# Product-key retrieval: raw logits with one shift at the end, five candidate strips, biased exponentials, and four gathered heads in the last group

## The chip, the cores and the metric

The kernel runs on one core of a Trainium2 chip. The time is that of the device in microseconds, the median of several runs. Engines are named as in the profile: PE (TensorE, matmul), DVE (VectorE), ACT (ScalarE), POOL (GpSimd) and SP (SyncE, which here only issues DMAs).

## The reference, cut to what matters

The network has four layers. The change touches one stage of the first one's second half: a retrieval of rows from a table by product keys. For each of 2304 tokens (18 tiles of 128) and each of 8 heads:

```python
q = (x @ Wq_pk).reshape(b, n, P, HEADS, DIM_KEY)          # P = 2 sides
sim = einsum('pbnhd,pkhd->pbnhk', q, pk_keys)             # 64 keys a side
scores, idx = top_k(sim, 16)                              # on each side
score = scores[0][..., :, None] + scores[1][..., None, :] # 16 x 16 sums
final_scores, pk_idx = top_k(score, 16)
kv_scores = softmax(final_scores)                         # 16 weights
k = einsum('bnhk,bnhkd->bnhd', kv_scores, keys_table[ind])
v = einsum('bnhk,bnhkd->bnhd', kv_scores, values_table[ind])
```

So every token and head needs the 16 best of 64 x 64 pairs of keys, a softmax over them, and the weighted sum of 16 table rows (a key and a value, 128 numbers together).

## The kernel before, in words

The whole stage is `dense_rows_stage`. What it makes (`kept`) is read by the attention stage behind it, once all of it is there.

Two ways lead to a head's rows. A **drawn head** (`DRAWN_HEADS`, three of eight) has its 16 rows gathered: VectorE works out row numbers, GpSimd issues 16 indirect DMAs (L978), ScalarE scales each row by its weight (`scale_drawn`, L1143), TensorE adds them up by 16 matmuls with the identity (`add_drawn`, L1034; each is two passes in the trace). A **dense head** (`DENSE_HEADS`, five of eight) weighs its whole table of 4096 rows, 128 rows at a time in 32 chunks. A chunk is a **turn** of the main loop:

- TensorE spreads the logits of the turn's keys and their marks out to 128 rows (`spread_chunk`, L1048 and L1049);
- ScalarE takes the exponential (L1209);
- VectorE sets to zero what isn't among the 16 and multiplies (L1389, `pk_W`), called weighing below;
- TensorE weighs the table's rows of two turns ago (`weigh_chunk`, L1059, two passes).

The next turn's spreading waits for the weighing of two turns ago. The 18 tiles lie in groups of 2, 4, 4, 4 and 4 (`GROUP_TILES`). A job is a dense head of a group: 5 x 5 = 25 jobs of 32 turns, 800 turns. In the first group a turn has 256 tokens, in the others 512.

While the turns of one group run, the tiles of the next are **chosen**: VectorE's `choose(t)`, a generator that yields after each **piece**. `PIECE_TURN` says at which of the tile's 36 turns (its **slot**, `slot_start`) each piece runs, right behind the weighing. A tile's pieces: the 16 best of 64 on both sides of 8 heads (pieces 0 to 19, by 8-element maxima, index searches and replacements, four to a piece); the sums of pairs that can be among the 16 best, in seven strips (`STRIPS`, 50 numbers in `cand`, L1273); the best 16 of these (pieces 22 to 25); peaks and shift (L1294, L1295); how deep each key of one side reaches (`depth`, L1301); then for each dense head a one-hot of both sides' keys (L1311) and its product with the depth (L1315), and for each drawn head the place of its 16 pairs (`at_place`, L1322), the row number at that place (`product` and its reduction, L1324 and L1329) and a cast (L1330). The sums of the exponentials (L1337), reciprocals and weights follow, and the logits less the maxima (L1349, L1351); at a group's end less the logarithm of the sums (L1358). The tiles of the first group are chosen before the first turn, with nothing beside them.

Around VectorE's pieces the other engines have work at fixed turns of a slot: the projection of the next tile and its similarities on TensorE at turns 19, 22 and 25 (`project`, `sims`), copied out by ScalarE a turn later (`copy_sims`); the marks of a dense head, 16 matmuls at `MARK_AT[h]`, three turns behind its one-hot; the exponential at `EXP_AT` (22); the logarithm at `LOG_AT` (33). A drawn head starts at `DRAW_AT + DRAW_STEP * j` of the slot behind its own: ScalarE scales four rows in each of four turns, TensorE adds them three turns later, four of 16 a turn. Both engines follow the order of the program, with semaphores between them. SP's queue loads tables, piles the parts of the logits (`pile`) and stores heads.

Two places where a wait is taken that the change touches:

```python
                        act.wait_ge(split, t - 1)        # copy_sims: the logits of t - 2 are taken
                    take_bank(5, sims_copied, 2 * t + side + 1)
                            if t >= 2:
                                dve.wait_ge(drawn_made, DRAWN_HEADS * (t - 2) + j + 1)
```

## Time and profile before

| | before |
|---|---|
| median of 3 runs | 3939.7 us (3937.59 to 3940.08) |
| the profiled execution | 3936.25 us, span 3934.4 us, 51410 instructions |
| PE busy over the span | 3150.2 us (80%) |
| DVE busy | 2544.5 us (65%) |
| ACT busy | 1360.2 us (35%) |
| POOL busy | 1221.1 us (31%) |
| weighing on DVE, L1389 | 800 instructions, 505.8 us |

The span is from the first to the last instruction. Shares of busy time are means over stages with different limits; the retrieval stage holds some 1600 us of the span. A matmul's end is modelled, so PE can look full where it isn't at its peak. A view of waits puts an engine's idle time down to what released it last; a wait for several things names the last one.

### The profile page before, as it was taken

How to read it: one execution, taken by the hardware profiler on the slowest of the kernel's cores; microseconds unless marked ns; L12 is line 12 of the kernel's file. 1: busy time of each engine (PE TensorE's matmuls, PEld its weight loads, DVE VectorE, ACT ScalarE, POOL GpSimd, SP SyncE). 2: the span in 40 equal slices, each digit the busy share in tenths (PEclk: the TensorE clock that was granted, in tenths of full speed). 3: DMA queues.
4: the chain of work that ended last, by engine and by line, in shares of the span. 5: the costliest groups of instructions: out<-in, count | busy, mean ns of one | idle time of the engine just before them, and what ended most of it. 6: DMA issues, size and time to landing. Idle time of an engine off the chain costs nothing. (4 is left out here: it accounts for less than half of the span.)

```text
span 3934.4 us, 51410 instructions
## 1 busy us (share of the span) xinstructions
PE 3150.2 (80%) x15226; PEld 1931.9 (49%) x15392; DVE 2544.5 (65%) x7294; ACT 1360.2 (35%) x2967; POOL 1221.1 (31%) x1221
## 2 busy tenths in 40 slices
PE   5546778998999999998999878677794734999787
PEld 4435654554555555544555554444573522444363
DVE  3487868997988897454666511355544468999812
ACT  3224444555555555542232310043333333000033
POOL 1067773664664666101000012140000001554400
PEclk8558989999999999999999878888896667999879
DMA  0113345444645464540000200000000004000000
GB/s 8 60 44 95 90 129 113 93 116 100 138 94 125 90 135 117 112 65 30 22 25 25 84 0 0 19 1 10 9 0 2 0 5 106 0 0 0 1 7 6
DMA packets 132982, 204.20 MB, mean 52 GB/s; under 512 B 41615, under 2 KB 101720, under 8 KB 129308
## 3 DMA queue, kind: packets, MB, share of 16 engines
q1 hardware_dynamic: 105115, 144.92, 16.4%
q0 software_dynamic: 27648, 56.68, 6.0%
q8 instruction: 99, 1.62, 0.2%
q14 instruction: 120, 0.98, 0.1%
HBM read 140.86 MB, written 10.03 MB: 38 GB/s over the span
## 5 line engine op out<-in xcount | busy, mean ns | idle before, releaser
L978 POOL DMA_INDIRECT pk_drawn<-in_rows,pk_row_of x864 | 879.3, 1018 | 555.5 <-issue 274.0
L1059 PE MATMUL psum<-pk_W,pk_kv 128*128 128x512 f32 (+1 forms) x1600 | 761.7, 558 | 1.9 <-issue 1.8
L1389 DVE SCALAR_TENSOR_TENSOR pk_W<-psum,pk_E 128x512 f32<-128x512 f32 (+1 forms) x800 | 505.8, 632 | 286.8 <-ACT pk_E L1209 272.0
L1209 ACT ACTIVATE pk_E<-psum 128x512 f32<-128x512 f32 (+1 forms) x800 | 442.0, 553 | 690.5 <-PE psum L1049 682.8
L3000 PE MATMUL psum<-tree_w,tree_x 128*128 128x512 bf16 x1692 | 382.4, 381 | 114.3 <-PEq L120 91.1
L1048 PE MATMUL psum<-pk_stack,pk_spread 128*128 128x512 bf16 (+1 forms) x710 | 257.4, 362 | 142.5 <-DVE pk_W L1389 127.5
L1059 PEld LDWEIGHTS psum<-pk_W,pk_kv 128*128 128x128 f32 x1600 | 296.8, 194 | 101.5 <-issue 7.3
L3000 PEld LDWEIGHTS psum<-tree_w,tree_x 128*128 (+1 forms) x1728 | 168.4, 99 | 314.6 <-issue 124.7
L3071 DVE COPY_PREDICATED leaf_acc<-leaf_path,psum 128x512 f32<-128x512 uint32 x468 | 310.9, 729 | 6.2 <-PE psum L3000 3.4
L1049 PE MATMUL psum<-pk_stack,pk_spread 128*128 128x512 bf16 (+1 forms) x800 | 290.4, 363 | 26.0 <-DMA pk_stack<-pk_parts 12.0
L1034 PEld LDWEIGHTS psum<-ident,pk_drawn 128*128 128x128 f32 x1728 | 243.9, 207 | 93.7 <-issue 85.9
L1143 ACT ACTIVATE pk_drawn<-pk_drawn,pk_weight 128x128 f32<-128x128 f32 x864 | 272.9, 391 | 35.1 <-DMA pk_drawn<-in_rows,pk_row_of 35.1
L1034 PE MATMUL psum<-ident,pk_drawn 128*128 128x128 f32 x1728 | 247.1, 291 | 19.8 <-ACT pk_drawn L1143 19.8
L1048 PEld LDWEIGHTS psum<-pk_stack,pk_spread 128*128 128x128 bf16 x800 | 79.2, 99 | 373.8 <-DVE pk_W L1389 325.8
L3043 POOL TENSOR_TENSOR leaf_acc<-leaf_acc,leaf_of_level 128x512 f32<-128x512 f32 x90 | 90.5, 1039 | 522.2 <-DVE leaf_acc L3071 522.2
L1671 DVE CUSTOM_DVE_ANT_0 peer_soft_masked<-psum,peer_soft_mask 64x576 f32<-64x576 f32 (+4 forms) x160 | 86.9, 543 | 167.1 <-PE psum L1511 83.8
L1799 POOL MEMSET rpe_act_in<- 9x1152 f32 x1 | 1.0, 1047 | 457.6 <-POOLq L369 457.6
L1016 PEld LDWEIGHTS psum<-pk_ranked,pk_onehot 128*128 128x128 bf16 x1440 | 109.2, 150 | 64.7 <-issue 43.9
L1652 ACT ACTIVATE peer_soft_pT<-psum 128x512 f32<-128x512 f32 x96 | 57.3, 597 | 236.6 <-PE psum L1537 236.6
L1016 PE MATMUL psum<-pk_ranked,pk_onehot 128*128 128x128 bf16 x1440 | 110.7, 234 | 33.6 <-DVE pk_onehot L1315 33.6
L2143 PE MATMUL psum<-rot_x,rot_w 128*85 x480 | 114.5, 390 | 26.0 <-PEq L120 24.9
L1511 PE MATMUL psum<-peer_soft_kv,peer_soft_qT 128*64 128x512 f32 (+4 forms) x320 | 127.1, 497 | 2.2 <-DVE peer_soft_stat L1671 2.2
(576 smaller groups left out, 5360.4 us busy)
## 6 DMA issues: line engine op xcount, KB each, us to landing
pk_kv<-in_kv SPq DMA_DIRECT2D x25, 2048.0 KB
pk_stack<-pk_parts SPq DMA_DIRECT2D x480, 64.0 KB
pk_drawn<-in_rows,pk_row_of POOLq DMA_INDIRECT x864
pk_stack<-pk_marks SPq DMA_DIRECT2D x160, 64.0 KB
peer_soft_kv<-peer_kept SPq DMA_DIRECT2D x32, 288.0 KB, 2.7
tree_weights_x<-in_tree_w SPq DMA_DIRECT2D x32, 256.0 KB, 4.5
peer_kept<-pk_made SPq DMA_DIRECT2D x20, 256.0 KB
pk_stack<-pk_parts SPq DMA_DIRECT2D x120, 32.0 KB
```

The costliest lines, as they stand in the source:

```text
L978: nc.gpsimd.indirect_dma_start(drawn[:, m % 2, r, :], None, I["rows"][:, :], bass.IndirectOffsetOnAxis(ap=row_of[:, t % 2, j, r:r + 1], ax ...
L1016: last = nc.tensor.matmul(ps[:, 6 + h // 4, h % 4 * P:(h % 4 + 1) * P], onehot[:, (DENSE_HEADS * t + h) % 2, :, :, r], ranked[:, r, :], st ...
L1034: made_now = nc.tensor.matmul(ps[:, 7, at_col:at_col + P], drawn[:, m % 2, r, :], core.ident[:, :], start=(r == 0), stop=(r == TOP - 1))
L1048: nc.tensor.matmul(ps[:, n % 2, 0:N], spread[:, 1, c % 2, :], of, start=True, stop=True)
L1049: nc.tensor.matmul(ps[:, 2 + n % 2, 0:N], spread[:, 0, c % 2, :], of, start=True, stop=True).then_inc(x_made, 1)
L1059: nc.tensor.matmul(ps[:, 4, 0:N], kv[:, k % 2, c, :], W[:, n % 3, 0:N], start=(c == 0), stop=(c == CHUNKS - 1)).then_inc(acc_done, 1)
L1143: nc.scalar.activation(drawn[:, m % 2, r, :], drawn[:, m % 2, r, :], ACT.Copy, scale=weight[:, t % 2, j, r:r + 1]).then_inc(scaled, 1)
L1209: nc.scalar.activation(E[:, n % 2, 0:width(k)], ps[:, 2 + n % 2, 0:width(k)], ACT.Exp).then_inc(e_made, 1)
L1389: nc.vector.scalar_tensor_tensor(W[:, n % 3, 0:width(k)], ps[:, n % 2, 0:width(k)], TOP + 0.5, E[:, n % 2, 0:width(k)], ALU.is_gt, ALU.mul ...
L1511: last = nc.tensor.matmul(ps[0:r, SCORE_BANKS[j], 0:min(w, BANK)], q, k[:, 0:min(w, BANK)], start=True, stop=True)
L3000: last = nc.tensor.matmul(ps[:, n % BANKS, :], x[:, bass.ds(t * P, P)], w[:, c * BANK:(c + 1) * BANK], start=(k == 0), stop=(k == len(prod ...
L3071: ins = nc.vector.copy_predicated(acc[:, u, level + 1, :, :], over(mask.bitcast(U32), D), bank)
```

## The change

The computation stays the same; who does what of it changes.

- The last group has four dense heads and four drawn ones: 24 jobs, 768 turns, 58 draws in place of 54. Counters of marks and draws become tables (`marked_before`, `copied_before`, `drawn_before`). Draws no longer start at a fixed turn behind each slot: they run on, 12 turns apart up to turn 616 and 16 apart after it.
- Five strips in place of seven, 54 numbers in `cand` in place of 50.
- Logits are kept raw: ScalarE copies them out of the bank of the similarities, a second copy beside `sim`. The maxima are taken off together with the logarithm, at the group's end. The semaphores `split` and `summed` go.
- The shift of the 16 scores is the bias of the exponential, which is therefore one instruction for each head; its accumulator gives the sum.
- `at_place` is laid out the other way round, with one number of `place16` repeated over 54 places.
- 47 pieces, a new `PIECE_TURN`, `LOG_AT` right behind `EXP_AT`.

```diff
-DENSE_HEADS = 5
-STRIPS = ((0, 1, 16), (1, 1, 8), (2, 1, 5), (3, 1, 4), (4, 1, 3), (5, 3, 2), (8, 8, 1))
+DENSE_HEADS = (5, 5, 5, 5, 4)
+DRAWN_MOST = HEADS - min(DENSE_HEADS)
+STRIPS = ((0, 1, 16), (1, 1, 8), (2, 2, 5), (4, 4, 3), (8, 8, 1))
...
-        draw_at = {slot_start(t + 1) + DRAW_AT + DRAW_STEP * j: DRAWN_HEADS * t + j
-                   for t in range(GROUP_TILES[0] - 1, TILES) for j in range(DRAWN_HEADS)}
+        draw_at, at_turn = {}, slot_start(GROUP_TILES[0]) + DRAW_AT
+        for m in range(first_drawn, len(draws)):
+            t = draws[m][0]
+            if draws[m - 1][0] != t and t + 1 < TILES and slot_start(t + 1) + DRAW_AT > at_turn:
+                at_turn = slot_start(t + 1) + DRAW_AT
+            draw_at[at_turn] = m
+            at_turn += DRAW_STEP if at_turn < LAST_DRAWS else LAST_STEP
...
-                    take_bank(5, sims_copied, 2 * t + side + 1)
+                    take_bank(5, logits_copied, 2 * t + side + 1)
...
                     if t >= 2 and side == 0:
-                        act.wait_ge(split, t - 1)
+                        act.wait_ge(listed, t - 1)
                     nc.scalar.activation(sim[:, t % 2, side, :, :], ps[:, 5, :].rearrange("p (q n) -> p q n", n=KEYS),
                                          ACT.Copy).then_inc(sims_copied, 1)
+                    g = group_of[t]
+                    if t == first_tile[g] and g >= 2 and side == 0:
+                        act.wait_ge(turned, first_job[g - 1])
+                    nc.scalar.activation(logits[:, g % 2, t - first_tile[g], 0:dense_in[t], side, :],
+                                         ps[:, 5, 0:dense_in[t] * KEYS].rearrange("p (q n) -> p q n", n=KEYS),
+                                         ACT.Copy).then_inc(logits_copied, 1)
...
-                    nc.scalar.activation(fvals[:, :, :], fvals[:, :, :], ACT.Exp).then_inc(exped, 1)
+                    for h in range(HEADS):
+                        last = nc.scalar.activation(fvals[:, h, :], fvals[:, h, :], ACT.Exp, bias=peaks[:, i, h:h + 1],
+                                                    accum_out=sums[:, i, h:h + 1])
+                    last.then_inc(exped, 1)
...
-                    steps.do(nc.vector.tensor_tensor(peaks[:, :], vals[:, 0, 0:HEADS, 0], vals[:, 1, 0:HEADS, 0], ALU.add))
-                    nc.vector.tensor_tensor(fvals[:, :, :], fvals[:, :, :], over(peaks[:, :], TOP), ALU.subtract
-                                            ).then_inc(shifted, 1)
+                    steps.settle()
+                    nc.vector.scalar_tensor_tensor(peaks[:, t - first_tile[g], :], vals[:, 0, 0:HEADS, 0], -1.0, vals[:, 1, 0:HEADS, 0],
+                                                   ALU.mult, ALU.subtract).then_inc(shifted, 1)
...
-                            steps.do(nc.vector.tensor_tensor(at_place[:, :, :], rows_of(place16[:, j, :], PAIRED), count64[:, 0:PAIRED, :],
+                            steps.do(nc.vector.tensor_tensor(at_place[:, :, :], over(place16[:, j, :], PAIRED), rows_of(count50[:, :], TOP),
                                                              ALU.is_equal))
-                            steps.do(nc.vector.tensor_tensor(product, at_place[:, :, :].rearrange("p n r -> p r n"),
+                            steps.do(nc.vector.tensor_tensor(product, at_place[:, :, :],
                                                              rows_of(cand[:, HEADS + j, :], TOP), ALU.mult))
...
-                            nc.vector.tensor_reduce(sums[:, i, :], fvals[:, :, :], AX.X, ALU.add).then_inc(summed, 1)
-                            dve.wait_ge(summed, t + 1)
-                            steps.do(nc.vector.reciprocal(inv_sums[:, :], sums[:, i, DENSE_HEADS:]))
+                            steps.do(nc.vector.reciprocal(inv_sums[:, 0:nr], sums[:, i, nd:]))
...
-                    steps.add(nc.vector.tensor_tensor(L[:, i, :, 0, :], X[:, 0, 0:DENSE_HEADS, :], over(vals[:, 0, 0:DENSE_HEADS, 0], KEYS), ALU.subtract))
-                    yield
-                    nc.vector.tensor_tensor(L[:, i, :, 1, :], X[:, 1, 0:DENSE_HEADS, :], over(vals[:, 1, 0:DENSE_HEADS, 0], KEYS), ALU.subtract
-                                            ).then_inc(split, 1)
-                    yield
                     if t + 1 in first_tile:
                         steps.settle()
                         dve.wait_ge(logged, g + 1)
+                        dve.wait_ge(logits_copied, 2 * first_tile[g + 1])
+                        L = logits[:, g % 2, :, :, 0, :]
+                        dve.wait_ge(shifted, first_tile[g + 1])
+                        steps.do(nc.vector.tensor_tensor(logs[:, 0:n, 0:nd], peaks[:, 0:n, 0:nd], logs[:, 0:n, 0:nd], ALU.subtract))
                         for i in range(n):
-                            last = nc.vector.tensor_tensor(L[:, i, :, 0, :], L[:, i, :, 0, :], over(logs[:, i, :], KEYS), ALU.subtract)
+                            last = nc.vector.tensor_tensor(L[:, i, 0:nd, :], L[:, i, 0:nd, :], over(logs[:, i, 0:nd], KEYS), ALU.add)
...
-PIECES = 29 + 2 * HEADS + 4
-PIECE_TURN = [s * 11 // 15 for s in range(PIECES)]
+PIECES = 29 + 2 * HEADS + 2
+PIECE_TURN = [s * 3 // 4 for s in range(PIECES)]
...
+LAST_DRAWS = 616
+LAST_STEP = 16
...
-LOG_AT = PIECE_TURN[29 + 4 * DRAWN_HEADS] + 3
+LOG_AT = EXP_AT + 1
```

## Rows read from the trace of the kernel before

**Rows 1.** Windows: start:end, length, busy us (instructions) by engine, granted clock, DMA share, GB/s.
```profile
188.00:307.00 119.00, 49.48 (x310) 41.98 (x310) 105.52 (x617) 31.51 (x91) 69.58 (x66) 0.61 0.24 65
...
1244.00:1563.00 319.00, 289.41 (x1389) 167.74 (x1412) 281.01 (x1123) 169.60 (x403) 193.35 (x193) 0.99 0.53 113
1563.00:1785.00 222.00, 219.04 (x737) 105.07 (x750) 115.12 (x168) 114.74 (x223) 23.32 (x25) 1.00 0.49 91
```
The engines stand in the order PE, PEld (weight loads), DVE, ACT, POOL.

**Rows 2.** Waits, 1244 to 1563, then (last line) 1563 to 1785: us, times, longest.
```profile
PEld psum L1048 <- DVE pk_W L1389: 70.0, 79, 2.9
...
POOL pk_drawn L978 <- issue: 59.6, 182, 2.3
DVE pk_W L1389 <- ACT pk_E L1209: 36.2, 38, 2.5
...
DVE pk_W L1389 <- ACT pk_E L1209: 108.5, 153, 2.5
```

**Rows 3.** Windows of line L1389 alone: length, DVE busy (turns).
```profile
1584.10:1648.10 64.00, 27.67 (x40) 1.00 0.53 102
1648.10:1784.50 136.40, 71.95 (x104) 1.00 0.40 68
```

**Rows 4.** One slot of 36 turns: its window, and VectorE's waits in it.
```profile
1317.20:1391.30 74.10, 67.42 (x339) 40.12 (x344) 67.64 (x276) 39.73 (x99) 49.02 (x49) 1.00 0.62 125
...
DVE pk_W L1389 <- ACT pk_E L1209: 5.3, 7, 1.2
```

**Rows 5.** Groups by form, 1244 to 1563: GpSimd's gathers.
```profile
L978 POOL DMA_INDIRECT pk_drawn<-in_rows,pk_row_of x193 | 194.3, 1007 | 126.0 <-PE psum L1034 66.3 <-issue 59.6
```

**Rows 6.** Timeline of VectorE in that slot: start, length.
```profile
1355.49 0.16 DVE L1294 TENSOR_TENSOR pk_peaks<-pk_vals 128x8 f32<-128x8 f32 x1
1355.68 0.29 DVE L1295 TENSOR_TENSOR pk_fvals<-pk_fvals,pk_peaks 128x128 f32<-128x128 f32 x1
1355.89 0.42 DVE L1301 TENSOR_REDUCE pk_depth<-pk_cand 128x5 f32<-128x80 f32 x3
```

**Rows 7.** Groups by form, 1244 to 1563: count, busy us, mean ns of one, idle before.
```profile
L1311 DVE TENSOR_TENSOR pk_onehot<-pk_idf,pk_count 128x2048 bf16<-128x2048 bf16 x20 | 24.5, 1226 | 0.1
...
L1324 DVE TENSOR_TENSOR pk_rest<-pk_at_place,pk_cand 128x800 f32<-128x800 bf16 x12 | 19.6, 1637 | 0.4
...
L1315 DVE TENSOR_TENSOR pk_onehot<-pk_onehot,pk_depth 128x1024 bf16<-128x1024 bf16 x20 | 13.8, 688 | 0.4
...
L1257 DVE FIND_INDEX8 pk_ids<-pk_vals,pk_rest 128x8 uint32<-128x64 f32 x64 | 12.7, 219 | 0.0
...
L1329 DVE TENSOR_REDUCE pk_found<-pk_rest 128x16 f32<-128x800 f32 x12 | 11.7, 976 | 0.0
...
L1322 DVE TENSOR_TENSOR pk_at_place<-pk_place,pk_count 128x800 bf16<-128x800 bf16 x12 | 7.1, 591 | 0.0
...
L1330 DVE CAST pk_row_of<-pk_found 128x16 uint32<-128x16 f32 x12 | 4.3, 356 | 0.4
...
L1349 DVE TENSOR_TENSOR pk_logits<-pk_sim,pk_vals 128x320 f32<-128x320 f32 x4 | 2.0, 490 | 0.0
...
L1337 DVE TENSOR_REDUCE pk_sums<-pk_fvals 128x8 f32<-128x128 f32 x4 | 1.1, 276 | 0.0
```

**Rows 8.** Groups by form, 0 to 1800: a strip's sum and a strip's reduction.
```profile
L1273 DVE TENSOR_TENSOR pk_cand<-pk_vals 128x88 f32<-128x88 f32 x36 | 8.9, 248 | 0.0
...
L1301 DVE TENSOR_REDUCE pk_depth<-pk_cand 128x5 f32<-128x20 f32 x18 | 3.0, 167 | 0.0
```

**Rows 9.** Groups by form, whole span: an fp32 product with unit steps, of a later stage.
```profile
L507 DVE TENSOR_TENSOR tree_weights_x<-tree_weights_x,tree_w 128x1024 f32<-128x1024 f32 x16 | 19.6, 1223 | 17.8 <-ACT tree_w L492 17.8
```

**Rows 10.** ScalarE's instructions: exponential and logarithm (group, one line), accumulator read (timeline).
```profile
L1209 ACT ACTIVATE pk_E<-psum 128x512 f32<-128x512 f32 x160 | 95.2, 595 | 148.1 <-PE psum L1049 145.6 <-DVE pk_W L1389 1.1 <-issue 1.0
...
L1127 ACT ACTIVATE pk_logs<-pk_sums x5: 213/220/220, 284.4 to 1529.5; 128x20 f32<-128x20 f32 x4, 128x10 f32<-128x10 f32 x1
...
3028.56 0.19 ACT L2724 ACTIVATION_READ_ACCUMULATOR sparse_signs<-sparse_row,sparse_col 128x1 f32 x1
```

**Rows 11.** Timeline of VectorE ahead of the first turn: the wait for the logarithm.
```profile
284.70 0.89 DVE L1358 TENSOR_TENSOR pk_logits<-pk_logits,pk_logs 128x320 f32<-128x320 f32 x2 [2.96 <-ACT pk_logs L1127]
```

More of the change, by code:

```diff
@@ L1066, in _ @@
                     sims(t, 1)
-                for h in range(DENSE_HEADS):
+                for h in range(dense_in[0]):
                     mark(0, h)
@@ L1074, in _ @@
                         add_drawn(m, r)
-                for h in range(DENSE_HEADS):
+                for h in range(dense_in[1]):
                     mark(1, h)
@@ L1138, in scale_drawn @@
                 def scale_drawn(m, r):
-                    t, j = draws[m]
+                    t, h = draws[m]
                     if r == 0:
@@ L1284, in choose @@
                         steps.settle()
-                        for j in range(DRAWN_HEADS):
-                            steps.add(nc.vector.max_index(place[:, j, lo:lo + 8], fvals[:, DENSE_HEADS + j, lo:lo + 8], cand[:, DENSE_HEADS + j, :]))
+                        for j in range(nr):
+                            steps.add(nc.vector.max_index(place[:, j, lo:lo + 8], fvals[:, nd + j, lo:lo + 8], cand[:, nd + j, :]))
                         steps.settle()
```

161 lines of the change are left out of this document (81 added, 80 removed).

## The prediction, made before the changed kernel was run

> **What bounds the kernel now.** I read the windows by stage first, since the change lies in one stage of ten. Retrieval runs from 188 to 1785 us of the span of 3934.4. In three stretches of it [rows 1] the reader is to see which engine has no room. From 188 to 307 VectorE is busy 105.5 of 119 us: the tiles of the first group are chosen with nothing beside them. From 1244 to 1563, one group of 160 turns with four tiles chosen beside it, VectorE is busy 281.0 of 319 and TensorE 289.4: both nearly full, at 1.99 us a turn. From 1563 to 1785, the last group, no tile is chosen any more: TensorE is busy 219.0 of 222, VectorE 115.1, and a turn costs 1.39 us.
>
> Waits come second [rows 2]. In the loaded group VectorE's weighing instruction waits 36.2 us for ScalarE's exponential, 38 times in 161, while TensorE waits 70.0 us for VectorE. So VectorE sets most turns, and TensorE sets the few where it has extras. In the last group VectorE waits 108.5 us in 153 of 160 turns: TensorE alone sets it.
>
> Third, the last group in its pieces [rows 3]: 104 turns without a drawn head take 136.4 us, 1.311 a turn. 40 turns ahead of them, in which three drawn heads are added take 64.0 us, where 40 x 1.311 would be 52.4: 11.6 us for three heads, 3.9 each.
>
> Fourth, one tile's slot of 36 turns, 1317.2 to 1391.3 [rows 4]: VectorE is busy 67.6 of 74.1 us and waits 5.3 us in seven places. A microsecond taken from its pieces is a microsecond off the slot, except where TensorE's extras then come out.
>
> **The last group: 160 turns become 128.** DENSE_HEADS falls from 5 to 4 there. Before, the group took 222.0 us. After: 128 x 1.311 = 167.8. By the new schedule of draws (step 12 until turn 616, then 16) the heads at turns 648, 664, 680, 696, 712, 728 and 744 are added in it, seven in place of three: 7 x 3.9 = 27.3. The 16 turns that are left of the old group (222.0 less both stretches) took 21.6, not 21.0: 0.6 more. Sum 195.7, so **-26 us**. The price of a head is a mean over three; at 3.5 or 4.5 each the seven would make 3 less or 4 more. Bounds: -22 to -29.
> GpSimd must gather each head in time: 16 gathers of 1.007 us [rows 5], with 0.33 between two (59.6 us for 182 in [rows 2]), are 21 us a head; 16 turns and one head's price are 16 x 1.311 + 3.9 = 24.9 us. It fits, by 4 us.
>
> **VectorE's work in a tile of five dense heads.** Between instructions without a wait the next begins some 0.085 us before the end of the one before; behind a settle it begins 0.035 after it [rows 6] (from 1355.49 to 1355.68, 0.19 for 0.16, and from 1355.68 to 1355.89, 0.21 for 0.29). So an instruction costs its duration less 0.085, and a settle adds 0.12.
> - The two subtractions of the maxima from the logits go: two of the first form of [rows 7], 2 x (0.490 - 0.085) = -0.81.
> - The sum of the exponentials goes to ScalarE: 0.276 - 0.085 + 0.12 = -0.31 [rows 7].
> - Peaks and shift took 0.40 from the first start to the next instruction [rows 6]; one instruction of 8 elements behind a settle is left, 0.20: -0.20.
> - Strips: a sum of 88 elements took 0.248 us [rows 8] and a product of 1024, fp32 with unit steps, 1.223 [rows 9], so 1.04 ns an element and 0.156 fixed, 0.071 after the overlap. Two fewer, 44 elements more: -0.10. Two reductions fewer (0.167 - 0.085 each [rows 8]), 20 elements more: -0.15.
> - The candidate row grows from 50 to 54 numbers. 16 maxima, 16 replacements and 6 index searches over it, each 4 elements at 1.04 ns, and one compare 20 longer: +0.18.
> - Each drawn head: the product of marks and candidates took 1.637 us for 800 elements [rows 7], where it reads the marks across; with unit steps 864 elements, by the rate of [rows 9], take 1.06: -0.58. The compare took 0.591 for 800 16-bit elements, well under 1.04 ns an element [rows 7]. Now one number of place16 is repeated 54 times as the innermost. No row here has that form in 16 bits; bounds are 0.64 (rate kept) and 1.06 (the rate of [rows 9]). I take 1.06, since the subtraction of [rows 7], the nearest row with a number repeated innermost (in fp32), 320 elements in 0.490, has that rate too: +0.47. The reduction grows by 64 elements: +0.07. Per head -0.04, three heads -0.12.
> Sum: **-1.5 us a tile**. Ends: -2.8 if the compare keeps its rate; +0.6 if the product stays at its old rate per element.
> The Trainium skill bears on the compare. "Vector Engine (DVE) Microarchitecture Reference", 5.1, says that the doubled rate for 16-bit operands wants an innermost step of one on every operand, and that a two-source operation reading one element 16 times ran at one a cycle. By that rule the sum stays; without it, it would be 1.3 lower. No run here shows it yet.
>
> The four tiles of the last group have one dense head less and one drawn head more. One pair of one-hots goes (1.226 + 0.688 [rows 7], less one overlap, 1.85), a drawn head comes (1.06 + 1.06 + 1.04 + 0.36 [rows 7], less overlaps, 3.35), with two more index searches (0.20 each with its load): +1.9. With -1.5 that is **+0.4 a tile**.
>
> **What the new piece order gives back.** Pieces lie at s*3//4 in place of s*11//15, 47 of them in place of 49. The seven waits [rows 4] lie where light pieces meet TensorE's extras: turns 7 to 10 (a drawn head), 19 to 22 (head, projection, similarities), 31 to 35 and the first turn (head, marks). In turns 7 to 11 there were seven pieces; the new order leaves six. Four index searches, 0.219 each [rows 7] and with their loads and the settle some 0.9 together, move on to turn 12, while TensorE's work stays (a quarter of a head, about 1 us by the 3.9, in each of four turns): 0.9 comes back as waiting. The other two places give and take: turn 22 loses the compare and product of a head to turn 23, but turns 34 and 35 had the two subtractions and now have one onehot piece and nothing. I take 1.0 back and -0.5 net a slot, with ends of -1.5 (nothing back) and +1.5 (3 us back, if all three places lose as much). Twelve slots: **-6**. The last four, with +0.4 of work, 0.4 for waiting: 4 x 0.8 = **+3.2**.
>
> **ScalarE** gets two more copies a tile (320 elements each; its exponential of 512 took 0.595 [rows 10], so 0.3 to 0.6, I take 0.45) and eight exponentials of 16 elements in place of one of 128. The nearest rows [rows 10] are a logarithm of up to 20 elements, 0.22 us, and an accumulator's read, 0.19: 0.2 to 0.4 each, I take 0.3. That is about 2.1 more in one turn, and 3.0 a tile. ScalarE is busy 39.7 us of a slot's 74.1 [rows 4]. The burst sits in turn 22, where no head is scaled (16 to 19, 28 to 31) and TensorE has its similarities: beside those it costs nothing. Without that cover it costs up to 3.8 a tile. The logarithm moves from turn 33 to 23, right behind the burst, with its table loads: 0.5 late in each of four groups, **+2**.
> The similarities' bank is freed one copy later, but TensorE comes back to it three turns on. The waits on split go, and nothing that VectorE or ScalarE waits for instead is late.
>
> **Before the turns** two tiles are chosen alone: 2 x 1.5 = 3.0 less. Of it 0.8 is lost, as the last subtractions stood in the 2.96 us that VectorE waits for the logarithm [rows 11], which the last marks set; and the first tile starts 0.45 late behind the extra copy: **-1.7**.
>
> Sum: -26 - 6 + 3.2 + 2 - 1.7 = **-28.5 us**. The profiled execution took 3936.25 us (its span 3934.4 and 1.85 around it): 3907.8. The median of the three runs lies 3.4 above it, so the forecast is **3911 us**. Its own range is 3900 to 3922.
>
> **Rivals.**
> 1. The tiles give all they have: no wait comes back (12 x 1.0 = 12), or the compare keeps its rate (18 x 3 x 0.42 = 23). 3911 less 12 to 23 is 3888 to 3899. For it: TensorE waits 70 us for VectorE in a group [rows 2]. Against: the light turns are those where TensorE is full. 0.16.
> 2. The new order loses in all three places: +1.5 in place of -0.5 in twelve slots and some 1 more in four, 28 us: 3939, within 3930 to 3945. The whole gain of the shorter group is then eaten. For it: VectorE and TensorE are each near 90% in a slot, so what counts is how their loads lie side by side. 0.14.
> 3. **Slower**: ScalarE's burst comes out. Eight exponentials and two copies, 3.8 us a tile, all on the path in 16 slots: +61 on 3911, 3972. It decides from 1.8 us a tile (28.5 / 16) exposed, so if half of it is. For it: it sits in front of the exponential that VectorE waits for. Against: ScalarE waits most of its idle time for TensorE. 0.07.
> 4. **Slower**, the gathers late: if gathering a head took 30 us, 5 more than the 24.9 that its turns last, the last seven would add 35 on 3911: 3946. It decides from 4.1 us late each (28.5 / 7). For it: with two buffers a gather starts only when the head before the last is added. Against: by the rows it takes 21. 0.03.
>
> **How the numbers follow.** The forecast has 0.60. The range that leaves out 2 in 10 is 3889 to 3930: it takes in rival 1 nearly whole and stops where rival 2 begins. About 0.2% (7.9 us) is what a measurement of this kernel can tell from no change: faster means under 3931.8. Faster: 0.60 + 0.16 + a half of rival 2 = 0.83; same: 0.06; slower: 0.11, from the rest of rival 2 and rivals 3 and 4.
>
> **What would show it.** The last group: 128 weighing turns within some 196 us, TensorE full. The compare at 1.06 us and the product at 1.06 in the groups by form. A slot of 36 turns at 73.6 in place of 74.1, VectorE's busy time in it 66.2, and its waits at 6 to 7 us. ScalarE's exponentials at 0.2 to 0.4 and no wait for ScalarE at turn 23. I am wrong if a slot's length moves by more than 1.5 either way, if a drawn head in the last group costs far from 3.9, or if GpSimd's landing is what scaling waits for there.

## The result, and the profile after

The changed kernel took 3874.2 us (median of 4 runs, 3862.4 to 3881.0), the kernel before beside it 3938.6 (3927.6 to 3940.1): a ratio of 0.9849, 95% interval 0.9812 to 0.9886. That is 64.5 us less by the medians and 59 by the ratio (45 to 74 by its interval), where 28.5 were forecast. The time lies below the range of 3889 to 3930.

Where it went is read off the two profiled executions by the number of the weighing (W0 is the first turn's, W640 the first of the last group). Twelve of the sixteen slots lie between W160 and W624, the stretch in which the experiments are compared. The prediction's own twelve are others, those from W0 to W480: it has -0.5 for each of these, +0.8 for each of the last four, and 0.5 a group for the logarithm.

| us | before | after | difference | forecast |
|---|---|---|---|---|
| first maxima to W0 | 119.1 | 119.6 | +0.5 | -1.7 |
| W0 to W160, four slots | 288.2 | 282.7 | -5.5 | -1.5 |
| W160 to W480, eight slots | 648.4 | 634.1 | -14.3 | -3 |
| W480 to W640, four slots | 319.1 | 313.7 | -5.4 | +3.7 |
| W640 to the last weighing | 220.8 | 193.2 | -27.6 | -26 |

Ahead of the retrieval the profiled execution of after was 9 us shorter and behind it 6 longer, in code that is the same.

The three stretches of [rows 1] again, after, the first one from the first maxima to W0:

```profile
178.70:298.30 119.60, 48.60 (x310) 41.73 (x310) 102.37 (x600) 38.13 (x128) 69.97 (x67) 0.64 0.24 67
1215.00:1529.00 314.00, 285.59 (x1350) 160.98 (x1349) 281.58 (x1116) 178.07 (x466) 186.44 (x188) 1.00 0.52 114
1529.00:1724.00 195.00, 193.23 (x748) 101.65 (x746) 91.90 (x134) 111.46 (x257) 88.09 (x93) 1.00 0.54 105
```

The last group still has TensorE full, 193 of 195 us. In the group of 160 turns VectorE is as busy as before, 281.6 us (its tiles have the fourth drawn head), and yet the group is 5 us shorter. The waits of after in that group, and (last line) in the last one, against [rows 2]:

```profile
PEld psum L1059 <- DVE pk_W L1402: 76.2, 95, 2.4
...
DVE pk_W L1402 <- ACT pk_E L1230: 29.9, 31, 3.2
...
DVE pk_W L1402 <- ACT pk_E L1230: 103.0, 124, 2.2
```

VectorE waits 6.3 us less for the exponential. The slot that answers to [rows 4], its window and VectorE's waits in it:

```profile
1285.80:1357.60 71.80, 66.69 (x329) 38.97 (x328) 67.70 (x274) 41.97 (x114) 48.45 (x49) 1.00 0.61 129
...
DVE pk_W L1402 <- ACT pk_E L1230: 3.1, 4, 1.3
```

The same busy time as before in 2.3 us less: the waits fell from 5.3 us in seven places to 3.1 in four. In the last group, the weighings alone (columns as in [rows 3]): all of it, then its last 15 turns, with no head drawn beside them.

```profile
1528.70:1721.90 193.20, 87.81 (x127) 1.00 0.55 106
...
1702.50:1721.90 19.40, 10.37 (x15) 1.00 0.01 1
```

19.4 / 15 = 1.29 a plain turn. The forms of after that answer to [rows 7], with ScalarE's exponential (L1141) and its second copy (L1133):

```profile
L1345 DVE TENSOR_TENSOR pk_rest<-pk_at_place,pk_cand 128x864 f32<-128x864 bf16 x58 | 61.5, 1060 | 2.0
L1343 DVE TENSOR_TENSOR pk_at_place<-pk_place,pk_count 128x864 bf16<-128x864 bf16 x58 | 60.7, 1047 | 0.0
L1350 DVE TENSOR_REDUCE pk_found<-pk_rest 128x16 f32<-128x864 f32 x58 | 60.5, 1044 | 1.9 <-PE psum L1045 1.7
L1141 ACT ACTIVATE pk_fvals<-pk_fvals,pk_peaks 128x16 f32<-128x16 f32 x144 | 42.0, 296 | 17.2 <-DVE pk_peaks L1316 17.2
...
L1133 ACT ACTIVATE pk_logits<-psum 128x320 f32<-128x320 f32 x28 | 12.3, 439 | 0.0
...
L1351 DVE CAST pk_row_of<-pk_found 128x16 uint32<-128x16 f32 x58 | 10.2, 176 | 2.0
```

So the prices of VectorE's instructions were right but for the cast (0.176 in place of 0.356), and the last group was. What is to be explained is the slots: 25.2 us less from W0 to W640, where my terms for them came to -0.8. 18.1 of it lies between W160 and W624.

### The profile page after: what moved, and what is told of

It is laid out like the page before. It is cut to its first block and busy times, and to the rows that moved or that the text cites. A ratio compares the mean times of both kernels' runs of the same rounds, so it can differ in the third digit from the quotient of the medians.

```text
span 3879.2 us, 51609 instructions
## 1 busy us (share of the span) xinstructions
PE 3110.2 (80%) x15324; PEld 1907.2 (49%) x15324; DVE 2497.7 (64%) x7145; ACT 1399.8 (36%) x3302; POOL 1266.3 (33%) x1287
## 3 DMA queue, kind: packets, MB, share of 16 engines
q1 hardware_dynamic: 102843, 140.72, 16.1%
## 5 line engine op out<-in xcount | busy, mean ns | idle before, releaser
L989 POOL DMA_INDIRECT pk_drawn<-in_rows,pk_row_of x928 | 924.3, 996 | 572.5 <-issue 292.6
L1070 PE MATMUL psum<-pk_W,pk_kv 128*128 128x512 f32 (+1 forms) x1536 | 725.5, 554 | 1.6 <-issue 1.5
L1402 DVE SCALAR_TENSOR_TENSOR pk_W<-psum,pk_E 128x512 f32<-128x512 f32 (+1 forms) x768 | 483.7, 630 | 278.3 <-ACT pk_E L1230 260.0
L1230 ACT ACTIVATE pk_E<-psum 128x512 f32<-128x512 f32 (+1 forms) x768 | 421.5, 550 | 599.9 <-PE psum L1060 588.9
L1059 PE MATMUL psum<-pk_stack,pk_spread 128*128 128x512 bf16 (+1 forms) x768 | 279.8, 364 | 155.2 <-DVE pk_W L1402 124.9
L1070 PEld LDWEIGHTS psum<-pk_W,pk_kv 128*128 128x128 f32 x1536 | 283.1, 193 | 96.3 <-issue 6.8
L1164 ACT ACTIVATE pk_drawn<-pk_drawn,pk_weight 128x128 f32<-128x128 f32 x928 | 293.4, 392 | 35.6 <-DMA pk_drawn<-in_rows,pk_row_of 35.6
L1060 PE MATMUL psum<-pk_stack,pk_spread 128*128 128x512 bf16 (+1 forms) x768 | 277.5, 361 | 0.0
L1045 PE MATMUL psum<-ident,pk_drawn 128*128 128x128 f32 x1856 | 256.5, 284 | 22.6 <-ACT pk_drawn L1164 22.6
```

Of the source, the lines that this page charges most:

```text
L989: nc.gpsimd.indirect_dma_start(drawn[:, m % 2, r, :], None, I["rows"][:, :], bass.IndirectOffsetOnAxis(ap=row_of[:, t % 2, h - dense_in[t] ...
L1045: made_now = nc.tensor.matmul(ps[:, 7, at_col:at_col + P], drawn[:, m % 2, r, :], core.ident[:, :], start=(r == 0), stop=(r == TOP - 1))
L1059: nc.tensor.matmul(ps[:, n % 2, 0:N], spread[:, 1, c % 2, :], of, start=True, stop=True)
L1060: nc.tensor.matmul(ps[:, 2 + n % 2, 0:N], spread[:, 0, c % 2, :], of, start=True, stop=True).then_inc(x_made, 1)
L1070: nc.tensor.matmul(ps[:, 4, 0:N], kv[:, k % 2, c, :], W[:, n % 3, 0:N], start=(c == 0), stop=(c == CHUNKS - 1)).then_inc(acc_done, 1)
L1164: nc.scalar.activation(drawn[:, m % 2, r, :], drawn[:, m % 2, r, :], ACT.Copy, scale=weight[:, t % 2, h - dense_in[t], r:r + 1]).then_inc( ...
```

## The experiments

All lengths from W160 to W624 are from one profiled execution each; "low" is the time in it in which the granted clock was at its lower level (1.2 in place of 2.4 GHz).

| kernel | W160 to W624 | low | W640 to last | time | ratio, interval |
|---|---|---|---|---|---|
| before | 940.2 | 35.3 | 220.8 | 3938.6 | |
| after | 922.1 | 11.1 | 193.2 | 3874.2 | 0.9849, .9812 to .9886 |
| e1 old places | 955.9 | 61.6 | 193.2 | 3901.3 | 0.9928, .9906 to .9950 |
| e2 new places alone | 917.6 | 12.9 | 225.6 | 3916.6 | 0.9972, .9953 to .9991 |
| e3 five dense heads | 916.9 | 7.3 | 221.8 | 3907.3 | 0.9943, .9927 to .9959 |
| e4 slots of 37 | 924.4 | 21.2 | 193.9 | 3895.3 | 0.9908, .9878 to .9937 |
| e5 burst later | 917.0 | 11.5 | 193.2 | 3864.7 | 0.9836, .9807 to .9866 |
| e6 heads earlier | 905.1 | 17.9 | 192.2 | 3857.3 | 0.9819, .9787 to .9852 |
| e7 more at turn 20 | 919.3 | 7.1 | 193.2 | 3875.3 | one run |
| e8 more at turn 25 | 931.2 | 5.4 | 193.2 | 3885.1 | one run |
| e9 both, e5 and e6 | 898.5 | 15.4 | 192.2 | 3847.3 | 0.9792, .9772 to .9812 |
| e10 step 12 at the end | 919.5 | 5.2 | 209.7 | 3883.3 | one run |
| e11 before, heads earlier | 907.9 | 2.0 | 220.2 | 3894.8 | 0.9930, .9909 to .9951 |
| e12 before, 20 more matmuls | 948.5 | 4.2 | 224.6 | 3943.2 | 1.0038, 1.0019 to 1.0056 |
| e13 before, 9 more matmuls | 923.5 | 2.4 | 223.1 | 3919.7 | 0.9984, .9966 to 1.0002 |
| e14 old places, heads earlier | 910.9 | 12.6 | 192.2 | 3864.4 | 0.9837, .9810 to .9863 |

The kernel before had medians of 3924 to 3939 us beside them, so ratios are compared and not times.

How far one execution can be trusted: after and e10 are the same program up to turn 616, and from W160 to W616 they took 904.5 and 901.9 us. The 2.6 lie around the changes of group, and after has a low stretch of 6.8 us at W319 where e10 has one of 3.4. So a difference of under 3 us in this stretch says nothing by itself. Single turns inside a slot are steadier: most of them agree within 0.02 us. The length of a turn is that from its weighing to the next one, and a mean is over the twelve slots. In after all the low time that is left stands at the changes of group.

### Is it the places or the work? (e1, e2, e3)

e1, on the kernel after:

```diff
-PIECE_TURN = [s * 3 // 4 for s in range(PIECES)]
+PIECE_TURN = [s * 11 // 15 for s in range(PIECES)]
```

> The changed kernel with its 47 pieces at the turns s*11//15 of the kernel before; marks, exponential and logarithm follow their pieces. Theory A (less VectorE work counts in full, whatever the order of pieces): the same as the changed kernel within 5 us, some 65 us under the kernel before. Theory B (the new order is what kept waits from coming back): 15 to 30 us slower than the changed kernel, 35 to 50 under the kernel before, and VectorE's waits in a slot 1 to 2 us longer. Theory C, my prediction's: the new order gives waits back, so the old one is 10 to 16 us faster.

e2, on the kernel before, the same line the other way round:

> The kernel before with its 49 pieces at s*3//4, nothing else changed. Theory A: within 5 us of the kernel before. Theory B: 10 to 25 us faster than it. Theory C: 10 to 16 us slower.

e3, on the kernel after:

```diff
-DENSE_HEADS = (5, 5, 5, 5, 4)
+DENSE_HEADS = (5, 5, 5, 5, 5)
...
-LAST_DRAWS = 616
+LAST_DRAWS = 800
```

> The changed kernel with five dense heads in the last group too (800 turns, 54 drawn heads, 12 turns apart throughout). If the last group is worth what the profile of after says (27.6 us for 32 turns less four more heads, and a little for its tiles): 28 to 33 us slower than the changed kernel, and some 32 to 36 us under the kernel before, which is then what the tiles give. If the two edits help each other, the distance to before is under 25.

Measured: the new places alone took 22.6 us off the stretch (e2 against before). VectorE's lesser work on top of them took 0.7 off (e3 against e2), which is within what two executions differ by. The lesser work at the old places made the stretch 15.7 longer (e1 against before): 6.2 of it in turn 19, where the clock was at its lower level in ten of twelve slots in place of five, and 5.9 in turn 23 of the three slots with the logarithm, which e1 has there too. And the shorter last group is worth 28.6 (e3's 221.8 less after's 193.2).

What follows: nearly the reverse of the prediction. The saving in VectorE's instructions, -1.5 a tile by the sum and -1.65 measured as busy time (67.30 to 65.65, means of the eight slots of five dense heads), bought next to nothing between W160 and W624. e3 shows how it was lost: against e2 its turns 19 and 21 are 0.19 and 0.12 us shorter and its turn 22 is 0.27 longer. ScalarE's added work is in e3 too, and not in e2: turn 23 of the three slots with the logarithm is 4.1 us longer in all. With that put aside, at most some 5 us came of the 15 by which VectorE's busy time fell in these twelve slots (66.92 to 65.64 a slot). The places bought more than all of it. In the first group's 160 shorter turns the lesser work did pay in part: e1 took 284.7 us and e3 285.8, against 288.2 before and 293.1 in e2. In time e3 is 9 us ahead of e2 (3907.3 and 3916.6), and in the profiled executions 7.3 us shorter in these turns and 3.8 in the last group, which has the same turns and heads in both.

### Where the places act: one heavy turn and what TensorE does behind it

The turn lengths of before show it. Turn 19 of a slot takes 1.64 to 1.79 us in six of the twelve slots, 2.11 in one, and 3.53 to 4.44 in five (those that begin at W160, 268, 320, 428 and 480), which hold the five low stretches of 6.8 us. Here is the one at W428, TensorE's matmuls in the timeline of the kernel before (start, length, and idle time ahead in brackets):

```profile
1172.80 0.39 PE L1048 MATMUL psum<-pk_stack,pk_spread 128*128 128x512 bf16 x1 [2.11 <-DVE pk_W L1389]
...
1173.26 1.91 PE L1059 MATMUL psum<-pk_W,pk_kv 128*128 128x512 f32 x2
1175.10 2.07 PE L996 MATMUL psum<-xnT,pk_w_pk 64*128 64x128 f32 x8
1177.10 2.07 PE L1034 MATMUL psum<-ident,pk_drawn 128*128 128x128 f32 x8
1178.97 0.63 PE L1048 MATMUL psum<-pk_stack,pk_spread 128*128 128x512 bf16 x1
...
1180.79 1.05 PE L1034 MATMUL psum<-ident,pk_drawn 128*128 128x128 f32 x8
```

and its windows (the number behind the five engines is the granted clock):

```profile
1168.30:1172.10 3.80, 2.38 (x8) 0.81 (x6) 3.73 (x33) 3.50 (x11) 2.89 (x4) 1.00 0.20 52
1172.10:1176.20 4.10, 3.40 (x9) 1.74 (x10) 4.07 (x33) 1.76 (x5) 3.19 (x4) 0.63 0.23 64
1176.20:1180.70 4.50, 4.50 (x17) 3.46 (x17) 1.76 (x10) 0.63 (x2) 2.42 (x3) 0.57 0.17 46
1180.70:1184.00 3.30, 3.30 (x21) 2.52 (x21) 2.05 (x8) 1.65 (x3) 0.00 (x0) 1.00 0.00 0
```

The reader is to see four things. In the first window VectorE has its heaviest piece, 3.73 of 3.80 us, and TensorE has only 2.38 us of work. Its idle time of 2.11 us begins there and ends at 1172.80. Right behind, the granted clock falls to half, and eight matmuls of a drawn head take 2.07 us there and 1.05 at 1180.79. And the work that falls under it is TensorE's largest lump of the slot, projection and drawn head together, while VectorE has light pieces: all of it shows. VectorE waits 2.71 us for the exponential.

The Trainium skill bears on this ("TensorE: Matmul & The Clock Gate", HAM oscillation): waits of TensorE between bursts can let its clock fall again at each of them, and the next burst then starts at half the rate. By that rule a heavy piece on VectorE has a price on TensorE; the trace agrees in five of the twelve slots, here with 1.00, 0.63, 0.57, 1.00 in the four windows, and in seven it does not.

TensorE's idle time there is 2.10 or 2.11 us in all twelve slots of before, also in the seven in which the clock did not fall.

After has its heavy piece two turns later, at 18 (3.88 us), and the longest idle time of TensorE in the same turns is 0.76 to 0.86 us in eight slots and 1.12 to 1.57 in the last four. Turns 19 and 20 take 1.14 and 0.95 us, and no slot has a long one.

### How much of it is the clock? (e12, e13)

e12 and e13 give TensorE something to do beside the heavy piece of the kernel before: a spreading matmul is repeated, with the same result to the same place. Nothing else changes. e12:

```diff
+                    for _ in range({17: 8, 18: 8, 19: 4}.get(pieces_until.get(n, (0, 0))[1], 0)):
+                        nc.tensor.matmul(ps[:, n % 2, 0:N], spread[:, 1, c % 2, :], of, start=True, stop=True)
```

> The kernel before, with the first spreading matmul of the turns 17, 18 and 19 of each slot repeated 8, 8 and 4 times more into the same bank (some 4.3 us more of TensorE's work a slot at 0.21 each, nothing new computed), where TensorE stands idle beside VectorE's turn of 3.7 us. In the kernel before, the granted clock is at its lower level for 35.3 us of the turns 160 to 624, mostly right behind that idle time, and five of twelve slots then have a turn 19 of 3.5 to 4.4 us where the others have 1.65. Theory D (the order of the pieces acts for the most part through the clock): the low stretches at turn 19 go, every slot has a turn 19 near 1.65, and the turns 160 to 624 (940.2) fall by 10 to 18 us though more work is done. Theory B' (only TensorE's extras against VectorE's pieces two turns ahead): no gain, 0 to 10 us slower.

Measured: the low clock at turn 19 was gone, but the stretch grew to 948.5. This missed. Turn 17 took 1.89 us in every slot (1.50 before) and turn 19 some 2.9 in most: twenty repeats a slot held up TensorE's own work. e13 has fewer, `{17: 6, 18: 3}`:

> The kernel before with spreading matmuls repeated, six at slot turn 17 and three at turn 18; the repeats write the same values to the same place, so nothing is left out. Theory D (TensorE stands idle beside VectorE's 3.7 us piece of turn 16, the granted clock falls, and turn 19 then takes 3.5 to 4.4 us in some slots): the low clock at turn 19 goes, turn 19 is near 1.65 us in every slot, and the stretch from weighing 160 to 624 falls from 940.2 us by 10 to 18. The rival (the drops cost little by themselves, or what is put in costs as much): the stretch stays within 5 us of 940 or rises.

Measured: turn 19 is 1.63 to 1.65 us in ten slots and the stretch 923.5, 16.7 less than before, within the 10 to 18. 16.1 of it lie in turns 19 and 20 of the five slots that had a low stretch. In the other seven these turns are as long as before to 0.02 us, so the added matmuls do nothing there by themselves. The same place in the slot at W428 of e13:

```profile
1166.03 1.16 PE L996 MATMUL psum<-xnT,pk_w_pk 64*128 64x128 f32 x8
1167.11 1.16 PE L1034 MATMUL psum<-ident,pk_drawn 128*128 128x128 f32 x8
1168.11 0.38 PE L1050 MATMUL psum<-pk_stack,pk_spread 128*128 128x512 bf16 x1
```

```profile
1160.10:1163.90 3.80, 3.80 (x17) 1.74 (x15) 3.73 (x32) 2.14 (x7) 2.89 (x4) 1.00 0.20 56
1163.90:1168.10 4.20, 4.04 (x22) 2.45 (x21) 4.17 (x34) 3.16 (x10) 3.29 (x4) 1.00 0.22 63
1168.10:1169.70 1.60, 1.60 (x9) 0.97 (x7) 1.57 (x9) 0.96 (x2) 1.29 (x2) 1.00 0.14 44
```

What follows: five low stretches cost the kernel before 16.7 us, 3.3 each. The new places, which have no low stretch in these turns either, gave 22.6, so the clock can be some three quarters of that; what they gave beyond it is not taken apart by a run. The timed gain of e13 is smaller and not certain, 0.9984 (0.9966 to 1.0002), 6 us with an interval of -13 to +1; its profiled execution was 5.6 us longer than before in the turns outside the stretch (2.4 before W160, 0.9 and 2.3 behind W624), where the added matmuls bring nothing, and 14.5 longer behind the stage, in code that is the same. So the size rests on the trace of one execution.

### What is left: lumps of both engines in the wrong order (e5 to e9, e11)

In after the longest wait of a slot without the logarithm is in turn 22. The turn is 2.66 us long and holds 1.29 of VectorE's work. VectorE's weighings of turns 20 to 23:

```profile
1322.83 0.68 DVE L1402 SCALAR_TENSOR_TENSOR pk_W<-psum,pk_E 128x512 f32<-128x512 f32 x1
1323.75 0.69 DVE L1402 SCALAR_TENSOR_TENSOR pk_W<-psum,pk_E 128x512 f32<-128x512 f32 x1
1326.36 0.69 DVE L1402 SCALAR_TENSOR_TENSOR pk_W<-psum,pk_E 128x512 f32<-128x512 f32 x1
1328.97 0.69 DVE L1402 SCALAR_TENSOR_TENSOR pk_W<-psum,pk_E 128x512 f32<-128x512 f32 x1 [1.32 <-ACT pk_E L1230]
```

and TensorE's matmuls beside them:

```profile
1324.67 0.38 PE L1059 MATMUL psum<-pk_stack,pk_spread 128*128 128x512 bf16 x1
...
1325.10 1.02 PE L1070 MATMUL psum<-pk_W,pk_kv 128*128 128x512 f32 x2
1325.96 1.03 PE L1015 MATMUL psum<-pk_keys,pk_pkT 128*128 128x256 f32 x4
1326.82 1.05 PE L1045 MATMUL psum<-ident,pk_drawn 128*128 128x128 f32 x8
1327.71 0.38 PE L1059 MATMUL psum<-pk_stack,pk_spread 128*128 128x512 bf16 x1
```

Similarities and a quarter of a drawn head stand ahead of the next spreading: 3.04 us between two spreadings. The spreading of turn n stands in order behind the extras of the turn before, and waits only for the weighing of turn n - 2. So TensorE's lump runs beside VectorE's pieces of one and two turns earlier, not beside those of its own turn. The prediction paired them by the same turn.

e7 puts 0.97 us of VectorE's work (a product of 864 elements into a buffer that nobody reads) into turn 20, e8 the same into turn 25, both on after:

```diff
+                        if a == 2:
+                            steps.add(nc.vector.tensor_tensor(spare[:, :], count64[:, :, :].rearrange("p k r -> p (k r)")[:, 0:864],
+                                                                  count64[:, :, :].rearrange("p k r -> p (k r)")[:, 0:864], ALU.mult))
```

> The changed kernel with one more VectorE product of 864 elements (0.97 us with its overlap) in each tile, in the piece of turn 20, ahead of the wait at turn 22. Theory B' (VectorE waits there anyway): a slot is under 0.3 us longer, the turns 160 to 624 under 4 us. Theory A (VectorE's work counts in full): 0.97 a slot, 12.6 us over 13 slots.

> The same product in the piece of turn 25, between VectorE's long turns, where it does not wait. Theory B' and theory A: 0.8 to 0.97 us a slot, 10 to 13 us in the turns 160 to 624.

Measured: in e7 turn 20 grew by 0.97 us and turn 22 shrank by 0.96, and the stretch was 919.3, where e10's execution of the unchanged turns took 919.5. In e8 turn 25 grew by 0.97 in each slot and no other turn of the slot gave any of it back: 931.2, which is 9.1 more than after and 11.7 more than e10. The same instruction is free two turns ahead of TensorE's lump and costs its whole time at turn 25. Turn 22 of e7 in VectorE's timeline, its wait down from 1.32:

```profile
1324.80 0.69 DVE L1406 SCALAR_TENSOR_TENSOR pk_W<-psum,pk_E 128x512 f32<-128x512 f32 x1 [0.48 <-ACT pk_E L1231]
```

e6 moves TensorE's side: heads are drawn two turns earlier, so the drawn head and the similarities no longer meet.

```diff
-        draw_at, at_turn = {}, slot_start(GROUP_TILES[0]) + DRAW_AT
+        draw_at, at_turn = {}, max(0, slot_start(GROUP_TILES[0]) + DRAW_AT)
...
-DRAW_AT = 16
+DRAW_AT = 14
...
-LAST_DRAWS = 616
+LAST_DRAWS = 614
```

> The changed kernel with drawn heads two turns earlier in a slot (14 in place of 16, behind the first group), so TensorE adds their quarters at turns 17 to 20, 29 to 32 and 5 to 8. Theory B': what TensorE does at turn n runs beside VectorE's pieces of turns n-2 and n-1, so the quarters come to lie beside the long turns 15 to 18 and the wait at turn 22 goes: 1 to 1.5 us a slot less, 12 to 20 us in the turns 160 to 624. If the loads meet turn by turn (as my prediction put it), the quarters at 17 and 18 lie beside VectorE's long turns 17 and 18 as well and those at 19, 20 beside the light ones: about 0.5 us a slot less.

Measured: turn 22 fell from 2.66 to 1.64 us, 12.2 of the 17.0 by which the stretch fell, and the last turn from 1.50 to 1.22. The same place in e6, with no drawn head between the similarities' matmuls and the next spreading:

```profile
1311.48 1.03 PE L1015 MATMUL psum<-pk_keys,pk_pkT 128*128 128x256 f32 x4
1312.34 0.38 PE L1059 MATMUL psum<-pk_stack,pk_spread 128*128 128x512 bf16 x1
```

e5 moves ScalarE's burst two turns later and parts the logarithm from it:

```diff
-EXP_AT = PIECE_TURN[26] + 3
-LOG_AT = EXP_AT + 1
+EXP_AT = PIECE_TURN[26] + 5
+LOG_AT = EXP_AT + 3
```

> The changed kernel with the exponentials at turn 24 of a slot in place of 22, and the logarithm at 27 in place of 23, behind VectorE's long turns. If ScalarE's burst is what takes VectorE's saving back (in the changed kernel the turns 22 and 23 are 0.6 us longer a slot than with the old work at the same places): 0.4 to 0.8 us a slot less, 7 to 12 us in all. If TensorE alone holds turn 22: no change within 2 us in the turns 160 to 624.

Measured: turn 23 fell from a mean of 3.13 to 2.78 us. All of that lies in the three slots with the logarithm, where it had been 4.48, 4.43 and 3.66; in the nine others it is 2.78 in both kernels. So the logarithm behind the burst cost 4.2 us in three groups, and the burst itself nothing at turn 23. The stretch lost 5.1, less than the 7 to 12 expected. By the time alone (0.9836 against 0.9849) nothing could be said.

e9 is both:

> The changed kernel with drawn heads two turns earlier and the exponentials at turn 24, the logarithm at 27, together. Alone the two took 17.0 and 5.1 us off the turns 160 to 624 (922.1 in the changed kernel). If each took a wait of its own: 899 to 902 for those turns, and a time some 20 to 25 us under the changed kernel's. If both took the same wait at turns 22 and 23: no better than 905.

Measured: 898.5, 23.6 less than after, where 17.0 and 5.1 add to 22.1; the time 3847.3 us, 0.9792 (0.9772 to 0.9812). With the head gone from turn 22 the burst's move shows there too: 1.64 us in e6, 1.25 in e9. e9 is the fastest version run, some 0.6% ahead of the changed kernel.

e11 gives the heads' earlier start to the kernel before:

```diff
-        draw_at = {slot_start(t + 1) + DRAW_AT + DRAW_STEP * j: DRAWN_HEADS * t + j
+        draw_at = {max(0, slot_start(t + 1) + DRAW_AT + DRAW_STEP * j): DRAWN_HEADS * t + j
...
-DRAW_AT = 16
+DRAW_AT = 14
```

> The kernel before with drawn heads two turns earlier. Its VectorE has its long turns at 16 and 18 and light ones at 19 and 20, and waits 2.1 us a slot at 19 and 20. Theory B' (TensorE's turn n runs beside VectorE's turns n-2 and n-1): quarters at 17 to 20 lie beside the turns 15 to 19, so the wait at 19 and 20 falls by 1 to 1.5 us a slot and the turns 160 to 624 (940.2 us) by 13 to 20. If loads meet in the same turn: the quarters come beside the light turns 17, 19 and 20 still, and nothing changes within 5 us.

Measured: no low stretch at turn 19 any more, and 907.9 us: 32.3 less than before, by a start two turns earlier (13 to 20 were expected). The first head's matmuls now begin at turn 17 in place of 19, and TensorE's idle time there fell from 2.1 to 0.3 us in eleven of twelve slots. 16.7 of them are the clock's by e13, since turns 19 and 20 are as long in e11 as in e13 (3.46 us together in ten of the slots); the other 15.6 are in other turns. The mean turns 9 and 10 fell from 1.65 and 1.91 to 1.39 and 1.25 us, and 34 and 35 from 1.48 and 2.37 to 1.16 and 1.65.

### Does VectorE's lesser work pay once the waits are gone? (e14)

e14 is e6 with `PIECE_TURN = [s * 11 // 15 ...]` and `LOG_AT = EXP_AT + 3`, which puts the exponentials at 22 and the logarithm at 25. It differs from e11 by VectorE's and ScalarE's changed work and by the last group.

> The changed kernel with VectorE's pieces at the places of the kernel before, the first head drawn at turn 14, the exponentials at 22 and the logarithm at 25. The kernel before with its heads drawn from turn 14 took 907.9 us from weighing 160 to 624. If VectorE's lesser work pays once no turn waits at 19 and 20: 890 to 897 us in this stretch, and 3845 to 3855 us in all. If it is given back whatever the places: 903 to 909 us, and 3860 to 3868 us in all (the last group's 27 us are in both).

Measured: 910.9 us, 3.0 more than e11, so the second answer, and a little beyond it. The slot at W356 in e11, its window and the wait of the weighing:

```profile
963.20:1035.00 71.80, 67.53 (x342) 40.43 (x347) 67.58 (x276) 39.61 (x98) 49.73 (x49) 1.00 0.68 138
...
DVE pk_W L1389 <- ACT pk_E L1209: 3.7, 4, 1.0
```

and the same slot in e14:

```profile
969.50:1041.10 71.60, 67.70 (x345) 40.32 (x344) 66.24 (x269) 41.89 (x116) 49.52 (x49) 1.00 0.64 136
...
DVE pk_W L1402 <- ACT pk_E L1230: 5.4, 5, 1.6
```

VectorE has 1.34 us less to do; the slot is 0.2 shorter, and the waits are 1.7 longer. TensorE is busy 67.5 and 67.7 us in both. So with either order of pieces and either start of the heads nearly all of VectorE's lesser work is given back as waits in this stretch: -0.7 (e3 against e2), +3.0 (e14 against e11), +15.7 (e1 against before). The low clock has a part in these: e14 has 10.7 us more of it than e11, which by e13's price (16.7 us for 34 us of low time) would be some 5, an estimate, so that some 2 us may have come through of the 10 by which VectorE's busy time fell (e14's last four slots, with four dense heads, have no less of it than e11's). e1 has 26.3 more, some 13 by the same price. By its time e14 stands 0.93% ahead of e11, which the shorter last group (28.7 us here from W624 on, 0.73%) nearly accounts for.

### Two limits (e4, e10)

e4 spreads the 47 pieces over slots of 37 turns:

```diff
-TILE_TURNS = 36
+TILE_TURNS = 37
...
-PIECE_TURN = [s * 3 // 4 for s in range(PIECES)]
+PIECE_TURN = [s * 10 // 13 for s in range(PIECES)]
...
-LAST_TURN_AT = 19
+LAST_TURN_AT = 22
```

> The changed kernel with slots of 37 turns in place of 36 (148 of a group's 160 turns have pieces), pieces at s*10//13, and the last job's logits turned three turns later. If VectorE's work is what sets a slot's time, the same work over 4 more turns a group takes VectorE's idle time out of the light zone: 5 to 15 us faster than the changed kernel. If the place of the pieces against TensorE's extras decides: anywhere from 10 faster to 15 slower, with the waits moved.

Measured: 924.4, but the last slot of 37 turns ends behind W624. By whole groups, W160 to W640, e4 took 957.3 us and after 947.9, and W0 to W160 292.5 and 282.7; in time e4 is 0.6% behind after (0.9908 and 0.9849). Spreading the work more evenly over turns made the kernel slower here. It also moves each piece against TensorE's lumps; no run parts the two.

e10 takes 12 turns between the last heads too (`LAST_STEP = 12`), to test the rival of late gathers:

> The changed kernel with the last heads 12 turns apart in place of 16. Turns 640 to the end now take 193.2 us. If gathers of some 20 us a head set the pace (12 turns and a head's price are 12 x 1.31 + 3.9 = 19.6 us): waits of ScalarE for landed rows appear, and the stretch gets longer by up to 5 us. If they do not: unchanged within 1 us, since each head costs TensorE the same wherever it is.

Measured: the last group took 209.7 us, 16.5 more. This missed too: I had thought the cover nearly enough at 12. What ScalarE waited for from 1500 us on in e10:

```profile
ACT pk_drawn L1164 <- DMA pk_drawn<-in_rows,pk_row_of: 13.4, 3, 8.0
```

In after there is no such line in the last group. The rival's mechanism is real, and begins between steps of 16 and 12.

## Why the prediction was wrong

**The last group** (-26): -27.6 measured. A plain turn 1.29 us in place of 1.311. The group's 193.2 us less 128 turns at 1.293 leave 27.7 for seven heads, 4.0 each where I had 3.9. Right, within its bounds. The gathers were in time.

**The prices of VectorE's work** (-1.5 a tile): right. The compare took 1.047 us, forecast 1.06; the product 1.060, forecast 1.06; the reduction 1.044. The place where the Trainium skill ("Vector Engine (DVE) Microarchitecture Reference", 5.1) was weighed came out for its rule: with one 16-bit number repeated innermost the compare ran at 1.21 ns an element, against 0.74 before. Busy time fell by 1.65 a slot. One term was missing: the cast of the row numbers took 0.176 us in place of 0.356 [rows 7] (0.302 over the whole stage), some 0.4 a tile. In the last group's tiles I had +0.4; measured +0.06, no change.

**The premise that carried them to the slot** fell. I took a microsecond from VectorE's pieces to be a microsecond off the slot but for 1.0 given back. Of 15 us in twelve slots 0.7 came off (e3 against e2), at most some 5 with ScalarE's logarithm put aside. What the runs show in its place: where VectorE waits two turns on, its work is free (e7), elsewhere it costs in full (e8), and TensorE is as full as VectorE (67.5 beside 67.6 us in e11's slot). That the shares of both were read as "VectorE sets most turns" was the mistake: a wait in one turn can be slack that the work two turns on takes up.

**"What the new piece order gives back"** is the step that failed. It had 1.0 back a slot, with ends of 0 and 3.0. In place of that the order gave 22.6 us over the twelve slots from W160 to W624, 1.9 each. Two errors met there. Light pieces were held against TensorE's extras of the same turn; they meet those of one or two turns later. So turns 19 and 20, where I saw as much given as taken, became short (2.60 and 2.21 us became 1.14 and 0.95). And TensorE's clock was in no term of the sum, and the 0.99 in the loaded group's window [rows 1] was read as full speed, where a turn-by-turn reading had turns of 4.4 us beside others of 1.65; by e13 it cost the kernel before 16.7 us. The prediction's own sign of being wrong came true: the slot of [rows 4] went from 74.1 to 71.8 us, by more than 1.5.

**The last four slots** (+0.8 each): -1.4 each measured (-5.4 in all to W640), for the same reason.

**ScalarE**: each exponential took 0.296, with the accumulator's read 0.29 from one to the next (forecast 0.3), and a copy 0.439 (0.45). The burst was hidden in after, as I had said: turn 23 is 2.78 us with it and without it (e5). The logarithm was mis-sized: 1.7, 1.7 and 0.9 us in its three slots of the stretch, where I had 0.5 a group.

**Before the turns** (-1.7): +0.5 measured, 2 off. The other ten kernels with the changed work took 116.9 to 120.1 us there and the four others with the old work 118.6 to 119.0, so next to none of the 1.7 came. Why was not tested.

Rival 1 lay nearest, with 3888 to 3899 still above the measured time, and not by its mechanism: it has the tiles' own saving as the gain, and in the stretch that saving was worth 0.7 us (e3). Rivals 2 to 4 did not happen, though e1 shows what rival 2 described in the old order: the lesser work with places that lose 15.7 us.

Left open: why the clock fell in only five of twelve slots of the kernel before, with the same idle time ahead in all. And e2 gained 22.6 us in the stretch but only 0.28% (11 us) in time: its profiled execution gave 4.9 back before W160 and 4.8 in the last group, where its code is that of before. 3.5 of the 4.8 lie in turns 680 to 684, beside a low stretch of 3.4 us; no run tells why it came.

## What to carry to other kernels

Where two engines are both near 90% in a loop, a saving on one of them is worth what the order of their lumps lets through, and that can be nothing. List each engine's work by turn, shift it by the number of turns that the buffers let it run ahead, and pull apart the turns in which two lumps of one engine meet: two moves (`DRAW_AT`, `EXP_AT`) gave 23.6 us here in twelve slots, more than VectorE's saved instructions would have given there at full worth (8 x 1.65 us, as the last four slots save none). And read the granted clock by turn, behind each stretch in which TensorE stands idle, before a sum is made.

## What was unexpected of the hardware

- An idle time of TensorE of 2.11 us ahead was followed by two windows at 0.63 and 0.57 of full clock; each such stretch cost 3.3 us of the loop (e13), and nine spreading matmuls that only repeat what is there took it away. The same 2.1 us stood in seven slots without that fall.
- A product of 16-bit sources with unit steps and an fp32 result took 1.051 us for 864 elements (e7), the same as the one with a repeated row (1.060):

```profile
L1327 DVE TENSOR_TENSOR pk_spare<-pk_count 128x864 f32<-128x864 bf16 x12 | 12.6, 1051 | 0.0
```

- An exponential of 16 elements took 0.296 us and one of 512 took 0.595 [rows 10]; eight small ones with their sums are 2.3 us.
